# Placing four sides' sums by a one-hot in the mixing matmuls of a graph-layer kernel

**Trace summary.** The page is one execution under the profiler, slowest core; times in us unless marked ns, Lnnn a source line. Parts: engine busy times, 40 slices in busy tenths (PEclk is TensorE's granted clock), DMA queues, the critical chain, the costliest instruction groups (busy, mean ns, idle before and its releaser), DMA issues.

```text
span 1152.8 us, 21994 instructions
## 1 busy us (share of the span) xinstructions
PE 841.4 (73%) x5118; PEld 405.0 (35%) x5119; DVE 890.8 (77%) x1955; ACT 420.1 (36%) x1612; POOL 533.6 (46%) x610
## 2 busy tenths in 40 slices
PE   2788779990686967778696777859587785951985
PEld 1344333440341514324151432416142341510465
DVE  4667768440798989989898998989899898964600
ACT  4887886336024042332405133240513324013040
POOL 3222210435746555664656566465556656123010
PEclk9799998995887988989798898979988898985965
DMA  8000002135856556775655577575656767324000
GB/s 154 1 0 0 0 1 74 37 119 173 297 211 235 185 193 217 260 260 212 241 185 194 208 260 260 212 252 186 221 182 246 260 230 252 102 107 106 1 11 7
DMA packets 58553, 183.07 MB, mean 159 GB/s; under 512 B 19940, under 2 KB 20068, under 8 KB 52588
## 3 DMA queue, kind: packets, MB, share of 16 engines
q0 software_dynamic: 28528, 88.43, 24.4%
q1 hardware_dynamic: 21048, 88.36, 20.4%
q10 hardware_dynamic: 8900, 5.55, 1.8%
HBM read 173.45 MB, written 8.86 MB: 158 GB/s over the span
## 4 chain that ended last, share of the span: by engine, by line
DVE 31%; DVEq 25%; PE 20%; issue 15%; POOL 3%; ACT 2%; DMA 2%; SPq 1%; POOLq 0%; ACTq 0%
DVE q_mem L735 28%; DVEq L291 11%; DVEq L729 9%; PE psum L1067 5%; PE psum L1053 4%; PE psum L974 3%; PE psum L985 3%; PE psum L1008 2%; DVEq L735 2%; POOL x_mem L522 2%; DVE x_mem L656 1%; PE psum L999 1%; PE psum L971 1%; DMA x_mem<-in_L_gnn_W 1%; ACT hot_mem L823 1%
## 5 line engine op out<-in xcount | busy, mean ns | idle before, releaser
L735 DVE TENSOR_TENSOR q_mem<-x_mem 128x448 f32 (+1 forms) x1334 | 722.7, 622 | 104.6 <-DMA x_mem<-h_rows,src_now 55.6
L1067 PE MATMUL psum<-q_mem,hot_mem 128*32 128x512 f32 x2584 | 419.4, 719 | 206.5 <-DVE q_mem L735 193.9
L522 POOL DMA_INDIRECT x_mem<-h_rows,src_now x323 | 399.6, 1237 | 269.2 <-DVE q_mem L735 175.4
L1067 PEld LDWEIGHTS psum<-q_mem,hot_mem 128*32 128x32 f32 x2584 | 100.2, 127 | 485.5 <-issue 376.0
L1053 PEld LDWEIGHTS psum<-S,ident 128*128 128x128 f32 x1664 | 203.1, 203 | 33.3 <-issue 33.3
L1053 PE MATMUL psum<-S,ident 128*128 128x32 f32 x1664 | 208.6, 287 | 0.0
L908 ACT ACTIVATE S<-psum,coef 128x32 f32<-128x32 f32 (+1 forms) x832 | 153.1, 369 | 128.1 <-PE psum L1067 105.5
L914 ACT ACTIVATE acc<-psum 128x512 f32<-128x512 f32 x13 | 7.8, 597 | 456.7 <-PE psum L1053 391.3
L656 DVE TENSOR_SCALAR x_mem<-x_mem,spare 128x320 bf16<-128x320 f16 x324 | 79.1, 301 | 39.8 <-issue 39.8
L518 POOL DMA_DIRECT2D out<-acc x55 | 49.3, 896 | 105.7 <-ACT acc L914 82.6
L985 PE MATMUL psum<-x_mem,hot_mem 128*128 128x320 bf16 x324 | 68.4, 338 | 28.7 <-DVE x_mem L656 14.1
(11 more groups left out here) (156 smaller groups left out, 399.2 us busy)
## 6 DMA issues: line engine op xcount, KB each, us to landing
x_mem<-in_edge_attr SPq DMA_DIRECT2D x44, 1024.0 KB
x_mem<-in_edge_attr SPq DMA_DIRECT2D x44, 768.0 KB
x_mem<-h_rows,src_now POOLq DMA_INDIRECT x323
x_mem<-in_edge_attr SPq DMA_DIRECT2D x2, 1792.0 KB
out<-acc POOLq DMA_DIRECT2D x55, 64.0 KB
x_mem<-in_x SPq DMA_DIRECT2D x1, 2304.0 KB
out<-x_mem ACTq DMA_DIRECT2D x9, 256.0 KB
h_rows<-x_mem ACTq DMA_DIRECT2D x9, 256.0 KB, 2.0
```

The costliest lines, as they stand in the source:

```text
L522: pool.indirect_dma_start(x1[:, t, :], None, h2_dram[:, :], bass.IndirectOffsetOnAxis(ap=now[:, t - first:t - first + 1].bitcast(u32), axis=0)
L735: return nc.vector.tensor_tensor(q[s % 2][:, 0:tiles, p % PG, :], x1[:, first:first + tiles, ds(a, U)], x2[:, first:first + tiles, ds(b, U ...
L1067: last = nc.tensor.matmul(ps[g][side * M:(side + 1) * M, :], hot[:, first + k, :], q[s % 2][:, k, :, :].rearrange("p n u -> p (n u)"), sta ...
```

**Old kernel.**

| what | value |
|---|---|
| median of the runs | 1152.48 us |
| the profiled execution | 1154.45 us |
| its span, first to last instruction | 1152.8 us |
| VectorE busy | 890.8 us, 77% |
| TensorE busy | 841.4 us, 73% |
| GpSimd busy | 533.6 us, 46% |
| ScalarE busy | 420.1 us, 36% |
| mean granted TensorE clock | 0.849 |

**Computes.**

```python
h = relu(layernorm(x))                       # layer 0
deg = segment_sum(1, src);  dis = rsqrt(deg)
x = x + relu(segment_sum(dis[src]*dis[dst] * (h @ W.T + b)[src], dst))
h = relu(layernorm(x))                       # layer 1
x1 = h[src].reshape(-1, 16, 32)              # one row of 512 for each edge
x2 = edge_attr.reshape(-1, 16, 32)
for each of 64 paths (i1, i2, i3), coefficient c:
    edge_out[:, i3, :] += c * x1[:, i1, :] * x2[:, i2, :]
x = x + segment_sum(edge_out, dst)
```

**Patch.** What it does, in the order of the program:

- **Item list.** The first 11 items stay. The twelfth has sides of 4, 4, 4 and 3 tiles and is cut in two halves of 8 and 7 tiles. It goes through the same functions as the others, with eight slots. Index loads are four DMAs for `dst` and four for `src`, in place of two and two.
- **Placing.** For each item VectorE works out (`place_items`, once, in the feature-splitting loop) the first output row of the four sides together and how many stretches of 128 rows they need. For each turn ScalarE writes `place`, a 128 x 128 one-hot from each partition of the sums to its row; it stands in `mix` where the identity stood. `acc` then holds 128 rows in order, and one DMA a turn adds them.
- **GpSimd's order.** First half: 14 gathers with no add among them. Second half: 7 gathers, the add, 7 gathers. Per item it loads three words in place of five. Each half has two semaphores for its gathers.
- **Among the products.** `load_pairs` is issued at the fourth product of each six in place of the first. After the 5th and 13th product of a block VectorE writes a zero constant of 128 x 16 into `pause`, which nothing reads. The fourth block's products don't reach these places.
- **Order.** `ORDER` and `ORDER_END` are 0, 1, 2, 3, as before. ScalarE's save waits, for the third block as for the fourth, until the eighth slot of the turn before is summed.
- **Memory.** The feature parts and the iota lie elsewhere; three of SyncE's first four edge loads are issued before the aggregation ends, in place of two, and the fourth no longer waits for the stores of `h2_dram`.

```diff
+    FULL = E // (P * TI)
+    ITEMS = FULL + 1
+    TL = 4
+    NORMAL, LAST_ITEM = [T] * S4, [TL] * (S4 - 1) + [TR + 1]
+    CUT_LAST = [[(0, TL // 2)] * S4, [(TL // 2, n) for n in LAST_ITEM]]
+    PAUSES = [PG // 4, 3 * PG // 4]
...
+        def product_turns(eng, item, turns, body):
+            many = eng.value_load(meta[0:1, ds(item + TURNS, 1)], min_val=1, max_val=WINDOWS * PLACES)
+            with eng.Fori(0, many) as again:
+                turn = eng.snap(turns, min_val=0, max_val=ITEMS * WINDOWS * PLACES - 1)
+                body(again, turn)
+                eng.reg_add(turns, turns, 1)
...
-                        if j == 0 and s == 2:
+                        if j == 0 and s == EARLY:
                             sp.wait_ge(agg_summed, C)
-                            for i in range(2):
-                                sp.wait_ge(h2_stored[i], 16 * (C // 2))
...
+            def add_rows(rows, turn):
+                row = pool.snap(rows, min_val=0, max_val=TOP)
+                pool.wait_ge(out_added, turn * 16 + 16)
+                pool.wait_ge(acc_ready, turn + 1)
+                pool.dma_start(out[ds(row, P), :], acc[:, :], accum_op=ALU.add).then_inc(out_added, 16)
+            def gather_turn(item, n_place, start, turn, cuts, landed):
                 for j in range(2):
                     pool.wait_ge(multiplied, group_before(turn, j * G))
...
                     pool.wait_ge(multiplied, group_before(turn, j * G + G - 1))
+                    gather(j, range(0, n // 2), landed[j][0])
+                    if j == 1:
+                        add_rows(older, turn)
+                    gather(j, range(n // 2, n), landed[j][1])
...
             for c in range(C + 2):
+                if c == C:
+                    place_items()
...
-                    if p < STEADY and p % CHUNK == 0:
+                    if p < STEADY and p % CHUNK == CHUNK // 2:
                         load_pairs(p // CHUNK + 1)
+                    if p % PG in PAUSES:
+                        cell = (2 * s + PAUSES.index(p % PG)) * (M // 2)
+                        nc.vector.memset(pause[:, cell:cell + M // 2], 0.0)
...
+            def place_sums(turn):
+                act.wait_ge(p_chain, turn * 7 + 1)
+                nc.scalar.activation(place[:, :], iota_p[:, :], ACT.Abs, scale=-1.0, bias=pos[:, :]).then_inc(p_chain, 1)
+                act.wait_ge(p_chain, turn * 7 + 2)
+                nc.scalar.activation(place[:, :], place[:, :], ACT.Relu, scale=-1.0, bias=1.0)
...
-            def save(turn):
+            def save(turn, slots_done):
                 act.wait_ge(mixed, turn + 1)
-                for g in range(G):
-                    act.wait_ge(summed, group_before(turn, G + g))
+                place_sums(turn)
+                for block in range(G):
+                    act.wait_ge(summed, group_before(turn, G + slots_done[block]))
...
-                    last = nc.tensor.matmul(ps[MIX][:, ds(at, U)], ident, S[:, p * U:(p + 1) * U], start=False, stop=True,
+                    last = nc.tensor.matmul(ps[MIX][:, ds(at, U)], place[:, :], S[:, p * U:(p + 1) * U], start=False, stop=True,
...
-            def sum_last(window, turn, at):
-                pe.wait_ge(hot_ready, turn * 2 + 2)
-                for g in range(G):
-                    sum_slot(turn, g, CUT_LAST, 0, True, True, 1 if g < G - 1 else 1 + G)
-                    if g == 0:
-                        pe.wait_ge(acc_ready, turn + 1)
-                    mix(g)
```

More of the change, by code:

```diff
@@ L57, in gnn_layers_kernel @@
     EXACT = 256
+    EARLY = 3
     PARTS = 3
@@ L206, in gnn_layers_kernel @@
         acc = sb("acc", [P, D], fp32)
[L207 to L212, removed]
+        more = sb("more", [P, 3 * (D // 2)], fp32)[:, :]
+        in_idx.at = 0
+        homes = []
+        for carve in (in_hot, Carve(S[:, :]), in_q, in_idx, Carve(bias_b), Carve(more), in_agg):
+            while carve.at + D // 2 <= carve.mem.shape[1] and len(homes) < PARTS * C:
+                homes.append(carve.take(D // 2))
+        assert len(homes) == PARTS * C
         parts = [[homes[i * C + c].bitcast(bf16) for c in range(C)] for i in range(PARTS)]
@@ L517, in add_rows @@
+            older = counter(pool, "pool_older", TOP)
+            def add_rows(rows, turn):
+                row = pool.snap(rows, min_val=0, max_val=TOP)
+                pool.wait_ge(out_added, turn * 16 + 16)
+                pool.wait_ge(acc_ready, turn + 1)
                 pool.sem_inc(pool_steps, 1)
-                pool.dma_start(out[ds(row, M), :], acc[s * M:(s + 1) * M, :], accum_op=ALU.add).then_inc(out_added, 16)
-            def gather(now, tiles, first, landed):
+                pool.dma_start(out[ds(row, P), :], acc[:, :], accum_op=ALU.add).then_inc(out_added, 16)
@@ L1056, in mix, with sum_slot @@
                     last.then_inc(mixed, 1)
-            def sum_slot(turn, s, cut, first, begin, end, done):
-                g, at = s % G, tiles_before(cut)
+            def sum_slot(turn, s, block, cut):
+                j, at = s // G, tiles_before(cut)
                 pe.wait_ge(multiplied, group(turn, s))
@@ L1066, in sum_slot, with sum_turn @@
                             k = at[side] + t
-                            last = nc.tensor.matmul(ps[g][side * M:(side + 1) * M, :], hot[:, first + k, :],
+                            last = nc.tensor.matmul(ps[block][side * M:(side + 1) * M, :], hot[:, j * TB + k, :],
                                                     q[s % 2][:, k, :, :].rearrange("p n u -> p (n u)"),
-                                                    start=(begin and t == 0), stop=(end and t == b - a - 1))
-                last.then_inc(summed, done)
-            def sum_turn(window, turn, at):
+                                                    start=(j == 0 and t == 0), stop=(j == 1 and t == b - a - 1))
+                last.then_inc(summed, 1)
+            def sum_turn(turn, cuts, orders):
                 for j in range(2):
                     pe.wait_ge(hot_ready, turn * 2 + (j + 1))
-                    for g in range(G):
-                        sum_slot(turn, j * G + g, CUT[j], j * TB, j == 0, j == 1, 1)
+                    for g, block in enumerate(orders[j]):
+                        sum_slot(turn, j * G + g, block, cuts[j])
                         if j == 0:
```

356 lines of the change are left out of this document (214 added, 142 removed).

**Estimate beforehand.** VectorE was taken to bound the eleven full turns, TensorE alone at half clock the end. Last item and end -29.1, full turns -5, first turn -2.5, start +1.3, counting +1: -34.3; 1154.45-34.3-2 = 1118 us, range 1096 to 1140.

**After the run.** New time over old: 0.9661, so faster.

| | before | after |
|---|---|---|
| median, us | 1151.91 (4 runs) | 1111.89 (4 runs: 1107.56 to 1120.48) |
| ratio, 95% interval | | 0.9661 [0.9621, 0.9702] |
| profiled execution, us | 1154.45 (span 1152.8) | 1120.48 (span 1118.5) |

The account below looks back on a forecast made before the run.

Parts of the forecast that it names:

- Constants: Among VectorE's products in the eleven full turns: 132 constants at 0.09 us each, nothing hiding them, +11.9 us.
- products wait behind GpSimd: Rival: constants let GpSimd in and the product behind each of 144 waits 0.5 us, +72, 1190 us; chance 0.08.
- -5 in full turns: Eleven full turns in sum: constants +11.9, loads -9.9 in first halves and -7 in second; between -20 and +10.
- Loads: Offset loads at the fourth product: idle 1.1 us falls to about 0.2, -9.9 in first halves; -7 in second halves.
- Less work for GpSimd is worth nothing in full turns: Full turns: no product waits for the gathers, issued in 22.5 of a half's 33 us, so less GpSimd work gains nothing.
- The start: Before the first product: index loads +1.3 us, counting +1, GpSimd's shorter work in the first turn -2.5.
- Last item: Twelfth item: the 23.77 us of VectorE idle go, shorter products are bound by the sequencer; kernel end 1123.7 for 1152.8, -29.1.
- last product at 1081.9 from a first at 1029.9: Last item's products, sequencer-bound: 22.7 us, then 27.9, plus 1.4 for constants and one boundary.
- TensorE at the half clock bounds the last item: Rival: a slot and a mixing take 11.8 us, sums end at 1101 in place of 1086.2, +15, 1133; chance 0.10.
- After the last product: Kernel's end: sums 4.3 us, 0.6, mixing 27.5 at half clock, 1.4 to the only add, 6.5 to the end, +1.5.
- mixed at full clock: Rival: the final mixing takes 14.8 us in place of 27.5, kernel 1105; chance 0.10.

**Why the prediction was right, step by step.**

- **Constants.** Their term was +11.9; measured are 144 x 0.01 = 1.5. A larger error was to see only a cost in them. The rival "products wait behind GpSimd" had the direction wrong: GpSimd waits behind products, and the product behind a constant starts 0.52 after its predecessor, so no gather let in there held it up. The term "-5 in full turns" held only with both edits together: the loads alone +48, with constants -8.
- **Loads.** The gap of 1.1 fell to 0.2, as worked out. Short turns last 64.9 where 66.8 was the mean of before: -1.9 each, forecast -0.45. Three long ones in the profiled execution (68.3 to 68.5) took 3.5 each back. With all short, the span would be 1108, near the spans of 1105.5 and 1107.0 of the two fastest executions, and the full turns would have gained 21, not 5.
- **Long turns** stood in no step. Their products wait for TensorE (0.97 and 1.39 above), which is at a granted 0.50 in two stretches of the turn's first half, of which one is the window 445.1 to 451.9 and the other ends at 441.7; a short turn has only one there (568.0 to 578.2). The two go together in the trace; that the second stretch is what makes the turn long is not shown.
- **"Less work for GpSimd is worth nothing in full turns"** held for the adds in their old places (65.0 to 65.5 with four, 64.7 to 65.1 with one), but not as a rule. I read it from the absence of a wait, with 33 us for a half and 22.5 of gathers. Fourteen us more of GpSimd in the middle of a half cost 10 to 12 a turn (76.4 to 79.1 for 65 to 68), and a turn with one gather held for 15 to 23 us is longer by 5 to 19.
- **The start** came out as forecast within 1.4 us, though one of its grounds was wrong: by the two kernels' shapes SyncE's index loads have 4% more pieces, not 9% (6178 for 5922). The features were issued at 9.48 in place of 8.70. The rows show the sums of the parts at 195.36 for 194.38, and the first gathers at 272.00. The chain to them now runs over the storing of h, no longer over an add.
- **Last item.** The 23.77 went, as forecast, and the sequencer's gaps appeared (0.8 and 1.4). The step that failed was "last product at 1081.9 from a first at 1029.9": 52 us, measured 65.9, of which 12.0 are waits for TensorE. The rival "TensorE at the half clock bounds the last item", given one chance in ten and +15, came true at +12. The row of 3.69 for a block had been read from a sequence that then held its clock; after took 7.04 for three of four blocks. Spreading the same mixing gives it back (1103 to 1105 in three versions). With the order of after, the profiled executions of four other versions lost only half as much or less (61 to 63 us), and two lost as much, so the +12 came in three of seven.
- **After the last product.** The forecast had 41.8, measured 36.3. The last sum took 2.47 for 4.3, since the grant was full again from 1083.4 on; the mixing took 22.74 for 27.5, its first 5 us at the full level (0.51 from 1090 on); from the add's issue 9.3 for 8.0. The rival "mixed at full clock" is wrong but for those 5 us.

Open: what makes a turn long in one execution and short in another; why, beside the large products, only the first gather of a half or behind an add is held and the ones behind it pass, while with the small two-input products the next ones are held too; what sets where the clock falls in the last item; the single add's own share in the 26.7 us after the last product, which was never tried alone.

**To carry to other kernels.**

- Where one engine is kept full with two-input instructions and GpSimd issues gathers beside it, count the holes before closing them: here gaps that looked like pure loss were what let GpSimd work. A memset of some 0.01 us every eight products does the same for 1.5 us a run, where undoing the loads' place cost 11.
- An engine with slack by its busy sum can still set the end of a stretch where it meets its lower clock. Read the duration of the same operation in the slowest stretch, not only in the best, and count with both.
- A forecast with a right total can be wrong in its parts. Comparing by stretches showed an error of 12 that the total hid.

**What the runs showed of the hardware.**

- A gather issued beside an unbroken stream of two-input products was held until the stream had an end or a hole: 22.4 us to its end, 14.6 us to a hole of 0.06; both ended 0.9 after that. One memset of 128x16 elements in the stream let it go (2.7), a two-input product of the same size only in part (3.7 to 4.1, one gather each).
- A memset of 128x16 between long products costs some 0.01 us (4.29 for 4.28 over eight products), though it shows 0.07 busy.
- TensorE, busy without a pause for 37.5 us of alternating sums and 32-column mixing, was granted 0.50 throughout; with the same order of sums and mixing, the version with the third save early mixed only the first block in 7.04, and the next three in 3.9 to 4.2.
